# Class rows of an expert scatter sent by SyncE through register addresses

### What is the reference?

```python
h = tokens(x)                                          # (4, 256, 192)
h = concatenate([cls_tok, h], axis=1)                  # (4, 257, 192)
h = h + attention(layernorm(h))                        # 8 heads
s = layernorm(h)
route = softmax(s @ router_w + router_b)
max_prob, max_ind = max(route), argmax(route)
out = 0
for e in range(8):                                     # w1, w2: 192x512, w3: 512x192
    mask = (max_ind == e)
    xe = where(mask, s, 0)
    out += where(mask, (silu(xe @ w1[e]) * (xe @ w2[e])) @ w3[e], 0)
return h + out.astype(bfloat16) * max_prob
```

### Which lines change?

SyncE waits until the DRAM area has been cleared and until positions, probabilities and rows are complete. Then, for each of the four class tokens, it loads the row number from `pos_i` into a register and starts one plain transfer of that row, all counted on the new semaphore `class_out`. It waits for these four and for the eight scatters of GpSimd, and then reads the slots as before. GpSimd no longer sends the class tile.

```diff
@@ -317,6 +317,7 @@
             sem(n) for n in ("xs_in", "xn3_ready", "xt3_t", "xt3_ev", "up1_mm", "up2_mm", "gate_ready", "hid_ready", "hid_t_t",
                              "hid_t_ev", "down_mm", "obf_ready", "y_ready"))
         y_out = [sem("y_out_even"), sem("y_out_odd")]
+        class_out = sem("class_out")
         more_in, stage_in = ([sem(n + "_even"), sem(n + "_odd")] for n in ("more_in", "stage_in"))
         grids_in, dve_done, h1_ready = (sem(n) for n in ("grids_in", "dve_done", "h1_ready"))
 
@@ -443,7 +444,18 @@
                 sp.dma_start(w3_sb[:, e * HC * C:(e + 1) * HC * C],
                              w3[e].rearrange("(p t) n -> p (t n)", t=HC)).then_inc(w_in[e], 16)
 
-            sp.wait_ge(row_out, 16 * TILES)
+            sp.wait_ge(empty_out, 16 * (E + 1))
+            sp.wait_ge(row_ids, 2)
+            sp.wait_ge(rstd2_ready, B)
+            sp.wait_ge(rows_ready, B + 1)
+            sp.wait_ge(prob_ready, B)
+            sp.wait_ge(pos_ready, B)
+            for b in range(B):
+                at = sp.value_load(pos_i[b:b + 1, CLS:TILES], min_val=0, max_val=PAD_ROW - 1)
+                sp.dma_start(scratch[bass.ds(at, 1), :], rows[b:b + 1, CLS, :]).then_inc(class_out, 16)
+
+            sp.wait_ge(class_out, 16 * B)
+            sp.wait_ge(row_out, 16 * CLS)
             for s in range(E):
                 after_slots(sp, xs_in, s, 16)
                 sp.dma_start(xs[:, s * ROW:(s + 1) * ROW], scratch[s * REG:s * REG + P, :]).then_inc(xs_in, 16)
@@ -560,10 +572,10 @@
             token_scores(CLS, B)
 
 
-            def scatter(t, n):
+            def scatter(t):
                 pool.indirect_dma_start(
-                    out=scratch, out_offset=bass.IndirectOffsetOnAxis(ap=pos_i[0:n, t:t + 1].bitcast(U32), axis=0),
-                    in_=rows[0:n, t, :], in_offset=None).then_inc(row_out, 16)
+                    out=scratch, out_offset=bass.IndirectOffsetOnAxis(ap=pos_i[:, t:t + 1].bitcast(U32), axis=0),
+                    in_=rows[:, t, :], in_offset=None).then_inc(row_out, 16)
 
             def row_deviations(b):
                 t, n = routed_tiles(b)
@@ -580,8 +592,8 @@
                 pool.wait_ge(rows_ready, b + 1 if b + 1 < B else B + 1)
                 if b == 0:
                     pool.wait_ge(empty_out, 16 * (E + 1))
-                for i in range(t, t + n):
-                    scatter(i, P if i < CLS else B)
+                for i in range(t, min(t + n, CLS)):
+                    scatter(i)
 
             def class_key_over(n):
```

### Where does the old version spend its time?

The page is one execution under the profiler, slowest core; times in us unless marked ns, Lnnn a source line. Parts: engine busy times, 40 slices in busy tenths (PEclk is TensorE's granted clock), DMA queues, the critical chain, the costliest instruction groups (busy, mean ns, idle before and its releaser), DMA issues. The chain is left out here.

```text
span 193.4 us, 3469 instructions
## 1 busy us (share of the span) xinstructions
PE 172.1 (89%) x1196; PEld 115.5 (60%) x1196; DVE 101.5 (52%) x337; ACT 68.7 (36%) x189; POOL 52.9 (27%) x80
## 2 busy tenths in 40 slices
PE   7999999989979999999998994768899999999830
PEld 3989896777748666667656562413366666655420
DVE  6889345493764666567777477711233333332300
ACT  2130123136456364344555513501233333333300
POOL 6877774141100110011041043620011111111240
PEclk9999999999999999999999998597999999999997
DMA  5971100499999999994010000112214995000000
GB/s 188 279 180 16 6 5 4 134 272 272 256 269 211 244 415 404 412 409 186 3 43 0 3 21 21 64 42 57 51 42 124 371 382 234 14 20 20 20 21 15
DMA packets 18095, 27.71 MB, mean 143 GB/s; under 512 B 2251, under 2 KB 14141, under 8 KB 18074
## 3 DMA queue, kind: packets, MB, share of 16 engines
q1 hardware_dynamic: 16258, 24.68, 42.2%
q0 software_dynamic: 1632, 2.07, 4.0%
q10 hardware_dynamic: 184, 0.69, 1.0%
HBM read 18.51 MB, written 9.11 MB: 143 GB/s over the span
## 5 line engine op out<-in xcount | busy, mean ns | idle before, releaser
L635 PE MATMUL psum<-wup_sb,area 64*128 64x512 f32 (+1 forms) x64 | 26.0, 657 | 0.6 <-ACT area L1068 0.6
L1414 DVE TENSOR_REDUCE nmax<-psum 128x2 f32<-128x512 f32 x32 | 20.4, 685 | 9.3 <-PE psum L635 9.3
L618 POOL DMA_INDIRECT out<-area,y_row x10 | 9.9, 992 | 51.1 <-DVE area L1608 51.1
L509 POOL DMA_INDIRECT area<-pix,idx_sb x22 | 21.4, 971 | 7.2 <-issue 6.0
L1151 ACT ACTIVATE area<-psum 128x512 f32<-128x512 f32 x32 | 17.1, 598 | 15.6 <-PE psum L635 15.6
L1068 ACT ACTIVATE area<-psum 128x256 f32<-128x256 f32 (+5 forms) x26 | 12.8, 494 | 20.4 <-PE psum L980 13.1
L635 PE MATMUL psum<-heads,wqk_sb 96*128 96x257 f32 (+1 forms) x80 | 19.5, 371 | 0.7 <-ACT heads L1068 0.5
L635 PE MATMUL psum<-heads 32*128 32x256 f32 x256 | 18.5, 399 | 0.9 <-DVE nmax L1414 0.7
L1599 DVE TENSOR_TENSOR area<-area,psum 128x512 f32<-128x512 f32 x10 | 6.9, 687 | 23.3 <-ACT area L1229 16.1
L635 PE MATMUL psum<-w_sb,wup_sb 128*128 128x192 f32 x80 | 17.2, 366 | 0.0
L635 PEld LDWEIGHTS psum<-heads,wqk_sb 96*128 96x128 f32 x80 | 12.9, 189 | 6.1 <-issue 4.0
(11 more groups left out here) (182 smaller groups left out, 270.6 us busy)
## 6 DMA issues: line engine op xcount, KB each, us to landing
routed_rows<-empty SPq DMA_DIRECT2D x8, 882.0 KB, 13.2
wup_sb<-wup SPq DMA_DIRECT2D x8, 768.0 KB, 14.1
w_sb<-w SPq DMA_DIRECT2D x8, 384.0 KB, 16.0
heads<-wup SPq DMA_DIRECT2D x4, 768.0 KB, 5.1
heads<-w SPq DMA_DIRECT2D x4, 384.0 KB, 5.9
area<-routed_rows SPq DMA_DIRECT2D x8, 98.0 KB, 1.9
k<-consts ACTq DMA_DIRECT2D x1, 660.5 KB
wqk_sb<-wqk SPq DMA_DIRECT2D x1, 384.0 KB, 5.5
```

The source lines that it names most:

```text
L509: pool.indirect_dma_start(out=dst, out_offset=None, in_=src, in_offset=bass.IndirectOffsetOnAxis(ap=idx_sb[:, col:col + 1].bitcast(U32), a ...
L618: pool.indirect_dma_start(out=out, out_offset=bass.IndirectOffsetOnAxis(ap=y_row[:, i:i + 1], axis=0), in_=y[:, i, :], in_offset=None, bou ...
L635: return pe.matmul(dst, lhs, rhs, start=first, stop=last)
L1414: dve.tensor_reduce(nmax[:, head // HG % 2, :, head % HG], S_BANK[head][:, :].rearrange("p (i n) -> p i n", i=HALVES), AX_X, ALU.max, nega ...
```

### How fast was the old version?

| | before |
|---|---|
| time, median of 3 | 195.96 us |
| the profiled execution: time, span | 195.34 us, 193.4 us |
| TensorE matmul busy | 172.1 us (89%) |
| VectorE busy | 101.5 us (52%) |
| ScalarE busy | 68.7 us (36%) |
| GpSimd busy | 52.9 us (27%), 80 instructions |
| GpSimd scatters into `scratch` (L564) | 9, 8.9 us, mean 991 ns |
| SyncE slot loads (L449) | 8, median 1.9 us to landing |
| mean granted TensorE clock | 0.967 |

### What did the forecast say?

TensorE was taken to wait for the last routed rows to reach DRAM and slot 0 to be read back. 1.3 us for later class rows, 0.4 for register loads and 0.3 for the clock made about 2 us: 197.9 us, range 195.2 to 200.6.

### Did it help?

New time over old: 1.0070, so slower.

The kernel became slower by 0.7%: 196.77 us, median of 20 runs (195.59 to 201.38), against 195.57 us for 20 runs of the kernel before (193.98 to 202.15). The ratio is 1.0070 with a 95% interval of 1.0044 to 1.0096, which is 0.9 to 1.9 us. The medians count all 20 runs of each, while every ratio in this document is taken from the fast ones alone, leaving out those more than 1.5% above the quickest.

The account below looks back on a forecast made before the run.

Parts of the forecast that it names:

- allowances for things that did not happen: Added to the path's loss: 0.4 us for dearer register loads and 0.3 us for a slower TensorE clock after idling.
- A shift of the first slot load: SyncE's slot load, at 128.10 before: a TensorE chain follows, so its shift should reach the end nearly one for one.
- GpSimd's last scatter: Without the class scatter at 126.15, GpSimd's last is the full tile at 124.88, 1.27 us earlier, done at about 126.8.
- the case of cheap SyncE rounds: Register loads cheap or overlapping issues: class rows land before the last full tile, path keeps 1.27 us, about 194.7 us.
- A round: On SyncE, one register load plus transfer start: 1.28 us, 0.7 of it the load; four issue at about 123.6 to 127.4.
- The first issue: SyncE's first class-row transfer: rounds begin at about 122.9, when positions and probabilities are ready, and it issues at about 123.6.
- The last row: SyncE's fourth class row, issued at about 127.4: lands 1.94 us later, at about 129.4, against 128.09 before.
- the 1.3 us forecast for the path: Wait for the last routed row: landing at about 129.4 instead of 128.09, so 1.3 us lost.
- the chance that a register load costs twice its 0.7 us: In SyncE's four rounds: doubled loads would cost 2.8 us more; 0.4 us was added for part of that chance.
- longer idling might stretch the slow clock: Slot 0's first eight matmuls, 4.71 us against 2.97 in the next slot: longer TensorE idling might slow them; 0.3 us added.

### Why was the prediction right, and which terms were off?

The main cause of the measured 0.7%: SyncE's four rounds, each a register load and then a transfer to the loaded row, run strictly one after another at 1.26 us and land later than GpSimd's scatter of the class tile did, so that the first slot load (SyncE's read of the first expert's 128 rows back from DRAM), for which TensorE waits, starts later. From the last position sum, VectorE's sum that gives the last rows their places, to the first slot load it took 5.52 us before and 6.46 us after. With the rounds added to the unchanged kernel it took 6.48 us; with eight rounds in the changed kernel in place of four, 11.97; with the four transfers kept but sent to fixed rows, without register loads, 4.72. In two profiles with the same pattern of the granted clock, the changed kernel's span was 1.0 us longer (195.1 against 194.1 us). The interval of the timed runs, 0.9 to 1.9 us around 1.4, holds this near its lower end; ten later runs of the changed kernel gave 2.0 us (1.0 to 3.1). What the few tenths above 1.0 us come from is open. One possible source is a clock pattern that the changed kernel takes more often; no run tests this.

The prediction was 197.9 us, 2 us slower, within a range of 195.2 to 200.6; measured were 196.77 us and 1.4 us by the ratio. The mechanism was right: the class rows, now sent one by one by SyncE, became the last to land. That the sum came so near is in part luck. Of its 2 us, 1.3 were for this mechanism, and they held two errors of opposite sign; 0.7 were allowances for things that did not happen. Step by step:

- A shift of the first slot load should reach the end nearly one for one, as a TensorE chain follows. It held: a stretch (last position sum to first slot load) longer by 0.92 us went with a span longer by 1.0 us.
- GpSimd's last scatter should be over 1.27 us earlier, landing as the class tile's did (1.94 us), and be off the path. It is off the path. Its size was off: with the class rows left out altogether, the path became only 0.79 us shorter, since a full tile of 128 rows lands in 2.36 us and not in the class tile's 1.94. This changed nothing in the sum, as SyncE ends later anyway, but the 194.7 us given for the case of cheap SyncE rounds was 0.5 us too good.
- A round was put at 1.28 us, from two later transfers with computed addresses. It held: the four transfers are issued 1.30, 1.27 and 1.24 us apart.
- The first issue was put 0.7 us, one register load, after the probabilities are ready. It came 1.3 us after (125.31 to 126.60): 0.16 us for SyncE's waits, 0.95 for the first load with its small steps (0.80 for a later one), and 0.18 for the steps at the transfer's line.
- The last row was to land in 1.94 us. This is the term of the path that was most mis-sized: it was taken from GpSimd's scatter, and SyncE's plain transfer of one row landed in 1.07 us. This error of -0.87 us and the +0.6 of the first issue partly cancel, and the 1.3 us forecast for the path became 0.94.
- 0.4 us were added for the chance that a register load costs twice its 0.7 us: not needed. A load is 0.49 + 0.15 us of work and 0.75 us with its small steps up to the transfer's line (126.96 to 127.71).
- 0.3 us were added because longer idling might stretch the slow clock over the first eight matmuls of slot 0: not seen in this change. In the two profiles with the same clock pattern these eight take 3.06 us both before and after, and in the second profile of the changed kernel TensorE's idle 1.49 us up to 134.12 was followed by a full clock. Nor was it seen where the clock was low on slot 0: with SyncE's rounds added to the unchanged kernel, a stretch of 6.48 us went with 4.60 us for the eight, against 4.71 us with the unchanged stretch of 5.52. The 4.71 us that suggested the allowance did stand at a low clock (0.59 over 132 to 136 us), but this was one of two patterns of the unchanged kernel; in the other the clock was low at 18 to 22 and 124 to 131.5 us and full on slot 0. Something of the kind did appear with eight rounds, where the wait was twice as long: 5.11 us, with the clock at 0.51 over 132 to 142 us.

The Trainium skill bears on two of these prices, the register load and the landing. Its page "DMA: Bandwidth & Descriptors", section "Latency and other measured facts", gives about 600 ns as the floor of a `tensor_load`. Taken as both pieces of a register load, the trace agrees, with 0.82 us for the first (125.47 to 126.29) and 0.67 us for a later one (126.96 to 127.63); the longer piece alone took 0.59 and 0.48 us. The section "Anatomy of one DMA — SWDGE (gpsimd) path" of the same page fits a fixed cost of about 2.0 us, plus a part that grows with the bytes, for transfers on GpSimd's path. GpSimd's landings of 1.94 us (four rows) and 2.36 us (128 rows) are near it. SyncE's one-row transfer, which is not one of GpSimd's, landed in 1.07 us.

### What carries over to other kernels?

A transfer to an address that the chip computes costs its queue a register load as well, here 1.26 us for both against 0.3 us for a transfer with a fixed address, and such rounds queue up on one engine. So count the rounds against the landing they have to beat. An estimate from the profile of the changed kernel: the second row's transfer was issued at 127.90 and with the fourth's 1.07 us landed at 128.97, before the last full tile at about 129.7 (127.33 + 2.36), while the fourth landed at 131.48; so two such rounds would not have moved the slot load, and four did. When one of several transfers into a joint wait is removed, the gain is the distance to the next landing, and a larger transfer lands later. Before a difference between two profiles is read as the change's, compare the granted clock over the whole span, and profile the same kernel twice.

### What did the runs show of the hardware?

- A one-row transfer of SyncE, issued with a register address, landed in DRAM in 1.06 to 1.08 us. GpSimd's indirect scatter took 1.94 us with four rows and 2.36 us with 128.
- The granted clock of TensorE fell to 0.5, which is 1.2 GHz, in two different patterns for one kernel: at 119 to 125.5 us and on slot 0 at 132 to 136, or at 18 to 22 and 124 to 131.5. Ahead of the fall at 119 us TensorE had idle time (busy for 2.99 of the 5 us from 115 to 120); ahead of the one at 18 us it had none (busy for all of 10 to 15 and 15 to 20, in the changed kernel's first profile). In the first profile of the kernel before it was just as busy there, and the clock stayed full. Between the two profiles of the kernel before, the last position sum stood 2.40 us later in the second (124.98 and not 122.58) and slot 0's eight matmuls were 1.65 us shorter (3.06 and not 4.71 us), which left 0.7 us in the span. The low clock is not all of the 2.40 us: 0.51 of them were there before it fell (VectorE's instruction that writes `vcls` started at 18.85 and not 18.34), after nine matmuls from 8.2 us on that took 3.09 us and not 2.47 at the full clock in both. A third pattern showed in the kernel with four fixed rows: 0.56 over 119 to 125.5 and full over 132 to 136 us. Differences under 1 us can be hidden by this if only one profile of each kernel is read.
- In the kernel with eight rounds one register load stood idle for 0.47 us between its two pieces, where all others took 0.03 to 0.04. No run explains it.
